# First attention: scores ahead of the out projection, logits moved, and zero products on TensorE

## What was changed

In the loop over the batches, two of the four groups of the next batch's first scores go ahead of the out projection and two behind it. The out projection of the batches from the fourth on is written to bank 2 and no longer to bank 7, and waits for that bank. Logits 0 to 3 move into the last round and logits 4 and 5 behind the last spread of the sums; their bank is 4 and no longer 6. Demodulation's products move behind the first scores, its diagonals on VectorE behind the loop, and `normalise` goes ahead of `split_output`. At eight places `keep_warm` newly issues products of zeros into bank 1 or 3, each 128 x 512; the call of four ahead of the last out projection goes.

```diff
--- before.py
+++ after.py
@@ -53,7 +53,7 @@
 END_CHUNK = {j: c + 1 for c, (j, fc) in enumerate(CHUNK_LIST)}
 JOBS_PER_LAYER = E * HALVES
 WARM_UP = 12
-LOGIT_BANK = (6, 7)
+LOGIT_BANK = (4, 7)
 KEY_BANK = (1, 3, 2, 2)
 VALUE_SLOTS = (6, 6, 6, 10)
 ROUTE_AFTER = (5, 8)
@@ -240,6 +240,11 @@
         PARTS = [(side, half, G) for half, sides in ((0, (1, 0)), (1, None)) for side, G in (
             [(w, i) for w in sides for i in range(GROUPS)] if sides else [(w, i) for i in range(GROUPS) for w in (1, 0)])]
         FIRST_PARTS = 2 * GROUPS
+
+        def mo_bank(b):
+
+            return 7 if b < PER_HALF - 1 else 2
+
         PART_BANK = [3, 4, 5, 6, 7, 3, 4, 5] + [2] * (2 * GROUPS)
 
 
@@ -331,17 +336,12 @@
                 part(n)
             pe.wait_ge(t_done, HALVES)
             part(FIRST_PARTS)
+            keep_warm(3, bank[1])
             pe.wait_ge(part_done, 5)
             for b in range(BATCH):
                 m = mm(bank[7][:, 64 * b:64 * (b + 1)], ts[:, SEQ * b:SEQ * (b + 1)], wc[:, 128:192])
             m.then_inc(v_mm, 1)
 
-
-            pe.wait_ge(wsq_done, 2)
-            pe.wait_ge(style_done, 1)
-            for w in range(2):
-                m = mm(bank[0][:, 32 + 8 * w:40 + 8 * w], wsq[:, w, :], style2[:, w, :])
-            m.then_inc(demod_mm, 1)
 
 
             def first_scores(b, r):
@@ -387,7 +387,11 @@
             def output_projection(b):
                 pe.wait_ge(ao_done, b + 1)
                 pe.wait_ge(ld_const, 32)
-                mm(bank[7][:, 0:SEQ], C("ow"), ao[:, SEQ * b:SEQ * (b + 1)]).then_inc(mo_mm, 1)
+                if b == PER_HALF - 1:
+                    pe.wait_ge(hs_done, HALVES)
+                elif b >= PER_HALF:
+                    pe.wait_ge(mo_done, b)
+                mm(bank[mo_bank(b)][:, 0:SEQ], C("ow"), ao[:, SEQ * b:SEQ * (b + 1)]).then_inc(mo_mm, 1)
 
             def logits(layer, t):
 
@@ -396,10 +400,18 @@
                 if t == BATCH - 1:
                     m.then_inc(rt_mm, 1)
 
+            keep_warm(4, bank[1])
             for r in range(4):
                 first_scores(0, r)
+            pe.wait_ge(wsq_done, 2)
+            pe.wait_ge(style_done, 1)
+            for w in range(2):
+                m = mm(bank[0][:, 32 + 8 * w:40 + 8 * w], wsq[:, w, :], style2[:, w, :])
+            m.then_inc(demod_mm, 1)
+            keep_warm(8, bank[1])
             minus_max(0)
             part(FIRST_PARTS + 1)
+            keep_warm(1, bank[3])
             for b in range(BATCH):
                 pe.wait_ge(q_done, b + 1)
                 for r in range(4):
@@ -414,36 +426,46 @@
                     pe.wait_ge(demod_done, 1)
                 if b >= 1:
                     spread_sums(b - 1)
+                keep_warm(1 if b else 4, bank[1])
+                if b + 1 < BATCH:
+                    first_scores(b + 1, 0)
+                    first_scores(b + 1, 1)
                 if b >= 2:
                     output_projection(b - 2)
-
+                if b + 1 < BATCH:
+                    first_scores(b + 1, 2)
+                    first_scores(b + 1, 3)
                 if b + 1 < PER_HALF:
                     part(FIRST_PARTS + 2 * b + 2)
                 elif b + 1 == PER_HALF:
                     skips(0)
-                if b + 1 < BATCH:
-                    for r in range(4):
-                        first_scores(b + 1, r)
+                elif b == BATCH - 1:
+                    pe.wait_ge(exp_done, 4 * b + 2)
+                    for t in range(4):
+                        logits(0, t)
                 if b == 0:
                     pe.wait_ge(v_done, 1)
-                if b >= 2:
+                if 2 <= b <= PER_HALF:
                     pe.wait_ge(mo_done, b - 1)
                 pe.wait_ge(exp_done, 4 * (b + 1))
                 for G in range(GROUPS):
                     sums(b, G)
                     if b + 1 < BATCH and G == MAX_AFTER:
+                        keep_warm(2 if b < PER_HALF else 3, bank[1])
                         minus_max(b + 1)
                     if G == MAX_AFTER + 1:
                         if b + 1 < PER_HALF:
                             part(FIRST_PARTS + 2 * b + 3)
                         elif b + 1 == PER_HALF:
                             skips(1)
-            for t in range(BATCH - 2):
-                logits(0, t)
+                if b + 1 < BATCH:
+                    keep_warm(1 if b < PER_HALF else 2, bank[3])
             spread_sums(BATCH - 1)
             output_projection(BATCH - 2)
+            logits(0, 4)
+            logits(0, 5)
+            keep_warm(3, bank[3])
             logits(0, BATCH - 2)
-            keep_warm(4, bank[3])
             output_projection(BATCH - 1)
             keep_warm(2, bank[3])
             logits(0, BATCH - 1)
@@ -641,7 +663,7 @@
             def first_output(b):
 
                 act.wait_ge(mo_mm, b + 1)
-                activate(mo[:, SEQ * b:SEQ * (b + 1)], bank[7][:, 0:SEQ], ACT.Identity, bias=C("ob0")).then_inc(mo_done, 1)
+                activate(mo[:, SEQ * b:SEQ * (b + 1)], bank[mo_bank(b)][:, 0:SEQ], ACT.Identity, bias=C("ob0")).then_inc(mo_done, 1)
 
             def read_values(b):
                 act.wait_ge(av_mm, b + 1)
@@ -924,19 +946,18 @@
                                 bank[1][:].rearrange("p (g t) -> p g t", g=GROUPS), ALU.add).then_inc(q_done, 1)
                 if b == 0:
                     demodulation()
+                if b >= 2:
+                    normalise(b - 2)
                 if b == BATCH - 2:
                     split_output(0, 0)
-                if b >= 2:
-                    normalise(b - 2)
                 if b < PER_HALF:
                     part_whole(FIRST_PARTS + 2 * b + 1)
                 elif b == PER_HALF:
                     skip_sum(1)
-                elif b == PER_HALF + 1:
-                    diagonals()
             dve.wait_ge(ld_const, 32)
             v.tensor_copy(sel[0:16, :], selp[:]).then_inc(sel_done, 1)
             normalise(BATCH - 2)
+            diagonals()
             normalise(BATCH - 1)
 
             wide = [128, BATCH, E]
```

## What the kernel has to compute

```python
# hs: 8 x 128 tokens x 128; 16 heads, 4 wide for q, k, v
scores = einsum('bhsk,bhtk->bhst', Q[..., :4], K) / sqrt(4)
attn = softmax(scores, axis=-1)
ao = einsum('bhst,bhtv->bhsv', attn, V)
mla_out = concat([ao, zeros]) @ o_w + o_b
probs = softmax(mla_out @ router_w + router_b)   # then top 2 of 8 experts
...
return hs + 0.3 * moe_out
```

## The kernel as it stood

| what | value |
|---|---|
| median of 3 runs | 305.4 us (304.76 to 306.43) |
| profiled execution | 305.12 us, span 303.3 us |
| TensorE busy | 250.5 us (83%) |
| VectorE busy | 221.6 us (73%) |
| ScalarE busy | 172.9 us (57%) |
| GpSimd busy | 102.0 us (34%) |
| mean granted TensorE clock | 0.833 of full speed |

### Profiler output for the unedited kernel

The page is one execution under the profiler, slowest core; times in us unless marked ns, Lnnn a source line. Parts: engine busy times, 40 slices in busy tenths (PEclk is TensorE's granted clock), DMA queues, the critical chain, the costliest instruction groups (busy, mean ns, idle before and its releaser), DMA issues.

```text
span 303.3 us, 4383 instructions
## 1 busy us (share of the span) xinstructions
PE 250.5 (83%) x1519; PEld 189.0 (62%) x1519; DVE 221.6 (73%) x386; ACT 172.9 (57%) x345; POOL 102.0 (34%) x76
## 2 busy tenths in 40 slices
PE   5775579879769899999982446789989999999994
PEld 1363345446447567888861446678578888888882
DVE  4089867667662589987788999968777667667665
ACT  1044445545442675888853433567567777777771
POOL 5186000000000007656428654430073563563110
PEclk9557555575555699999998597999999999999998
DMA  7733000000000000302002200000002202000001
GB/s 176 250 82 116 13 0 2 1 2 2 0 2 0 0 2 10 130 1 71 0 0 76 66 1 0 0 2 0 0 1 72 69 0 71 0 0 2 1 0 70
DMA packets 3156, 9.80 MB, mean 32 GB/s; under 512 B 365, under 2 KB 365, under 8 KB 3069
## 3 DMA queue, kind: packets, MB, share of 16 engines
q1 hardware_dynamic: 3134, 9.52, 10.8%
HBM read 8.99 MB, written 0.52 MB: 31 GB/s over the span
## 4 chain that ended last, share of the span: by engine, by line
PE 60%; DVE 27%; ACT 5%; issue 4%; DMA 3%; DVEq 0%; ACTq 0%
PE bank L271 59%; DVE negm L913 6%; DMA early<-in_cond_pack 3%; DVE early L1094 3%; DVE g_lo L1055 2%; DVE val L1101 2%; DVE probs L1131 1%; ACT hi L608 1%; DVE qhl L863 1%; DVE bank L1107 1%; DVE cbs L1064 1%; DVE total L1122 1%; DVE weighted L1039 1%; ACT probs L608 1%; ACT g_hi L608 1%
## 5 line engine op out<-in xcount | busy, mean ns | idle before, releaser
L1055 DVE TENSOR_TENSOR g_lo<-bank,g_hi 128x512 fp32r<-128x512 f32 x96 | 66.1, 690 | 30.2 <-ACT bank L608 28.8
L1205 POOL TENSOR_TENSOR x<-x,weighted 128x512 f32<-128x512 f32 x26 | 33.6, 1293 | 70.2 <-DVE weighted L1042 36.5
L608 ACT ACTIVATE g_hi<-bank 128x512 fp32r<-128x512 f32 x64 | 38.3, 598 | 24.2 <-PE bank L271 24.1
L271 PE MATMUL bank<-g_hi,w_hi 128*128 128x512 f32 x96 | 38.5, 401 | 3.4 <-DVE g_lo L1055 2.9
L271 PE MATMUL bank<-mo_hi,w_hi 128*128 128x512 f32 x96 | 38.7, 403 | 0.5 <-DVE mo_lo L888 0.5
L608 ACT ACTIVATE bank<-bank 128x512 f32<-128x512 f32 x64 | 37.9, 593 | 0.0
L271 PE MATMUL bank<-mo_hi,w_lo 128*128 128x512 f32 x96 | 37.8, 394 | 0.0
L271 PE MATMUL bank<-mo_lo,w_hi 128*128 128x512 f32 x96 | 37.8, 394 | 0.0
L271 PE MATMUL bank<-g_lo,w_hi 128*128 128x512 f32 x96 | 37.4, 390 | 0.0
L271 PE MATMUL bank<-g_hi,w_lo 128*128 128x512 f32 x96 | 37.4, 390 | 0.0
L1205 POOL TENSOR_TENSOR x<-xhs,weighted 128x512 f32<-128x512 f32 x2 | 2.6, 1292 | 87.1 <-DVE weighted L1039 87.1
(11 more groups left out here) (154 smaller groups left out, 445.9 us busy)
## 6 DMA issues: line engine op xcount, KB each, us to landing
raw<-in_w_layer SPq DMA_DIRECT2D x8, 512.0 KB, 3.6
raw<-in_w_layer SPq DMA_DIRECT2D x8, 256.0 KB, 2.8
early<-in_cond_pack SPq DMA_DIRECT2D x1, 1145.6 KB
xT<-in_x_t SPq DMA_DIRECT2D x1, 512.0 KB, 10.2
out_t<-x SPq DMA_DIRECT2D x2, 256.0 KB, 2.0
const<-in_const_pack SPq DMA_DIRECT2D x1, 469.0 KB, 10.9
projp<-in_proj_pack SPq DMA_DIRECT2D x1, 449.5 KB, 9.2
selp<-in_sel_pack SPq DMA_DIRECT2D x1, 64.0 KB, 10.8
```

The lines of the kernel that those rows point to most:

```text
L271: return nc.tensor.matmul(dst, lhs, rhs, start=start, stop=stop, **kw)
L608: return nc.scalar.activation(dst, src, func, **kw)
L1055: v.tensor_tensor(g_lo[:, c % 3, :], bank[1 + c % 3][:], g_hi[:, c % 3, :].bitcast(F32), ALU.subtract).then_inc(lo_done, 1)
L1205: p.tensor_tensor(x1[:, tokens], before[:, tokens], weighted[:, j % 2, :], ALU.add).then_inc(acc_done, 1)
```

## On the chip

Run time went down by 3.7%.

The changed kernel takes 294.09 us (median; 293.57 to 299.09), beside 305.08 us for the kernel before in the same measurement: a ratio of 0.963, with a 95% interval of 0.958 to 0.968. An execution over 1.5% above the fastest of its kernel, as the one of 299.09 us here, counts as slow and stays out of the ratios. The profiled execution took 293.57 us with a span of 291.8 us, 11.5 us less than the span before. The mean granted clock of TensorE rose from 0.833 to 0.933.

What follows compares the result with a forecast made beforehand. The first attention was taken as bound by TensorE at half clock alternating with VectorE's reductions. Savings of 9 + 2 + 1 - 1 = 11 us gave 294.5 us, range 288.5 to 302 us.

Steps and rivals of the forecast that it cites:

- The clock: First attention: zero products filling the waits bring TensorE to a later stretch's busy share, giving full clock in most rounds.
- The rounds: First attention: TensorE's 5.03 us per round would halve at best; 1.3 us saved in each of seven rounds, 9 us.
- The order of the scores: Rounds: two of four score groups before the out projection start reductions earlier; nearly cancels with zero products at half clock.
- The logits: Behind the last round: six logit products stood ahead of the last sums; about 2 of 2.73 us leave the path.
- The tail's clock: Tail behind the rounds: a faster clock gives perhaps 1 us.
- The cost: Zero products added outside true waits cost about 1 us.
- The other side: Rounds: clock not lifted, roughly fifty zero products overrun waits by half a microsecond per round; near 308 us; slower: 0.07.

Runs made afterwards that it cites:

- the order alone: Changed kernel without the zero products added in and ahead of the rounds; new order, moved logits and tail zero products stay: 300.08 us, ratio 0.981.

## Review

### Why the prediction was right

**Main cause.** The zero products put between TensorE's own products hold its full clock through the first attention. In the profiles the granted clock there went from about 0.5 to 1.00, and the seven rounds from 50.92 to 42.26 us. With the zero products in and ahead of the rounds taken out and everything else of the change kept, the clock was 0.50, the rounds took 51.07 us and the kernel 300.1 us in place of 294.1 us. With those inside the rounds alone taken out, the clock was 0.50 again from 56 us on and the kernel took 300.7 us. The same zero products, put alone into the kernel before, took it from 305.2 to 297.2 us.

**The clock.** The prediction took the full clock from a later stretch of the kernel before, which kept 1.00 with TensorE busy for 3.76 of 5 us: the filled rounds should reach such a share. The clock came as forecast, but this ground does not hold, so that step was right in part by luck. The rounds of the kernel before already had a higher share, 17.35 of 20 us, at a clock of 0.50; with the new order and no zero products it was 18.41 of 20 us, still at 0.50; with the zero products 18.20 of 20 us ran at 1.00. The zero products made the difference, and the busy share did not; what in them does it, no run shows.

**The rounds.** The prediction said that filled waits would keep the clock up and save 1.3 us in each of seven rounds, 9 us in all. Measured are 8.66 us, 1.24 us each. It also said that VectorE and ScalarE would keep the 5.03 us of TensorE from halving. That held: a round at full clock took 5.6 to 7.1 us, with TensorE and ScalarE's exponentials in the chain, and VectorE's work on the queries and the normalisation in the last rounds; the idle time of VectorE ahead of its reductions fell from 11.3 to 5.6 us.

**The order of the scores.** The prediction gave it no gain of its own beside the zero products, since the two nearly cancel at half clock. They did not cancel there: with none of the added zero products ahead of the rounds, the first two rounds, run mostly at half clock, took 7.25 and 8.11 us, against 6.83 and 7.34 us before. Without zero products the order left the rounds where they were (51.07 against 50.92 us): the third was 1.0 us longer and the last 1.1 us shorter. At full clock the first four rounds took 24.97 us, and 24.52 us with the zero products alone in the kernel before. The third is the longer one in the changed kernel (7.12 against 6.21 us): TensorE waits there 0.94 us for ScalarE's copy of the out projection, and 0.35 us with the zero products alone. ScalarE makes that copy behind the one of a part of the keys and queries, and the product of that part now follows all four groups of scores. Putting all scores back behind the out projection cost 0.1 to 0.24 us per round in the last three. The last round's gain belongs to a part that the prediction did not price: VectorE now normalises ahead of splitting the first expert's input, for which the spread of the sums and what follows it had to wait. At full clock that round took 6.98 us with the zero products alone, and 5.93 us in the changed kernel with the scores put back; TensorE's wait for VectorE's normalised sums ahead of that spread was 1.31 us in the one and 0.25 us in the other. This is read from the timelines and was not isolated.

**The logits.** The prediction took 2 us off the tail for the products moved ahead. At half clock, with the order alone, the tail fell from 14.57 to 12.57 us. Of this 1.5 us lie ahead of the last spread of the sums, where the logits left, and 0.5 us behind it, where one zero product fewer stands. The new bank of the out projection also takes away a wait of 1.04 us ahead of the last sums; its share and that of the logits were not separated.

**The tail's clock.** This term was mis-sized: "perhaps 1 us" was 3.1 us (12.57 us at half clock, 9.48 us at full clock). The tail is a chain of small products that wait for one another, and three zero products in the middle of it took 1.44 us themselves at half clock, 0.81 us at full clock.

**The cost.** The prediction took off 1 us for zero products outside true waits. No run separates this cost from the gain of the rounds; taken together, 8 us were forecast and 8.66 us measured. The zero products do not all stand in waits: from the fourth round into the fifth the chain runs through 4.94 us of TensorE without a pause, and three zero products are among them; in the tail three took 0.81 us at full clock.

**What the prediction left out.** 2.06 us came back behind the attention. There TensorE, now faster, waits 0.42 us for the split input and 1.37 us for VectorE's first lower part, and its clock falls to half for about 3.3 us. With six zero products in place of one in that wait the clock stayed 1.00 and the rest of the kernel took 202.19 us, as in the kernel before (202.20 us), against 204.26 us. By the timelines 1.30 us of this lie at the first expert and 0.8 us in the second attention, where the clock also differs (0.66 to 0.67 against 0.83 to 0.84); why it differs there stays open.

So a gain in the tail that was put 2.1 us too low and a loss of 2.06 us that was not foreseen cancelled, by luck: 8.66 + 2.0 + 3.1 - 2.1 - 0.2 = 11.5 us, where 11 us had been forecast.

**The other side.** The way to a slower kernel was zero products that overrun the waits by half a microsecond per round because small products do not lift the clock. The rounds' own products indeed did not hold it (0.50 without zero products). The overrun exists too: with no zero products ahead of the rounds, the first two rounds took 0.82 and 0.65 us longer than with no zero products at all. It did not last, since the zero products inside the rounds had raised the clock for good by the end of the third.

**What stays open.** Zero products alone save 7.9 us, the order alone about 5 us, both 11 us. In the profile of the order alone, only 2.0 us of its gain can be put down to it; whether its faster executions had the full clock in part of the rounds was not seen.

### What to carry to other kernels

Where TensorE and another engine take turns and TensorE's granted clock is at half, first read what its share of a round would be at full clock and what it waits for; products of zeros in those waits can then bring the clock up, as they did here, above all those inside the loop. Follow the clock past the stage: an engine that has become faster reaches the next wait earlier, and can lose there what it won. Judge such a change by the stages of several profiles, since the same code can keep or lose the clock from one execution to the next.

### What the runs showed of the hardware that was not expected

- The same busy share was met at either clock. Without zero products TensorE was busy for 18.41 of 20 us at a granted clock of 0.50, with them for 18.20 of 20 us at 1.00, over the same stretch of the rounds. The Trainium skill ("TensorE: Matmul & The Clock Gate", section "What's actually happening") says that "the default state is throttled, and activity releases the throttle"; the two levels agree with it, while the busy share in these rows does not tell which of them was granted.
- The clock fell after short idle times. Behind the attention TensorE had idled 0.42 and 1.37 us when it fell; at the same place it did not fall after waits of 1.02 us in the kernel before and 1.28 us with the zero products alone. In the run with six zero products at the first expert it fell between 50 and 55 us, around a wait of 0.95 us for ScalarE; the changed kernel had the same wait, of 0.94 us, and kept 1.00. The same page of the Trainium skill, in the section "A second HAM failure mode: psum-queue depth-cycling", describes a clock that swings when TensorE pauses briefly between groups of products; these rows agree in that short pauses stood ahead of each fall, but pauses of the same length were also followed by none.
- Which of the two happens varies with the execution: that run took 291.5 us once and 295.4 and 295.6 us in others, with mean clocks of 0.941, 0.920 and 0.919.
